# Cross-attention on stacked rows: four heads by 27 keys, numerators and denominators in the projection's layout

## What was changed

Keys are laid out in three chunks of 27 rows (starting at 0, 25 and 50, so that two of the 77 keys' places overlap on either side), and four heads by 27 keys are stacked to 108 rows. Scores, exponentials, values and probabilities use these 108 rows; the exponential is 108 x 384. The values of a head stand at their 32-channel group's columns and are zero elsewhere (`keep`), so the numerators come out in the layout that Wo takes, and a second set of products with `keep` as the weights gives the denominators in the same layout; VectorE takes a reciprocal of 128 x 128 and multiplies. The turns, the copies between them, the reordered Wo and the unread products inside the steps are gone. The four maxima of a step follow one another on VectorE, which now also makes the two casts that GpSimd made. For the stacked values the context is spread into `cx` on GpSimd, and each sequence's values are made in three products and masked by VectorE; those of layer 0 from the ninth on are made two chunks per step inside the steps, those of layer 1 in the drain and behind it. The pipeline is six steps deep, the norm of a sequence is taken for two at a time, and six of layer 1's sixteen blocks of expert weights are turned in the drain. The bias of the output in layer 1 is added by a product of three bfloat16 rows.

```diff
-DEEP = 9
+NC = 3
+KC = 27
+KS = 25
+M = G * KC
+V_EARLY = ((), ((0, 1), (1, 2), (2, 3), (3, 0)), ((4, 6), (5, 7)), ((6, 7),), ((7, 7),))
+DEEP = 6
...
+            def spread(n):
...
+                src = ctxT[:, n % B * KL:(n % B + 1) * KL]
+                pool.tensor_copy(cx[n % UN][:, :, :].rearrange("p c (j k) -> p c j k", j=G), windows(src, 1, G))\
+                    .then_inc(cx_made, 1)
+            SPREADS = {0: (0, 1, 2, 3), 1: (4, 5), 2: (6, 7), 3: (8, 9), 4: (10, 11), 8: (12,), 9: (13,), 11: (14,), 12: (15,),
+                       B + 1: (B, B + 1), B + 2: (B + 2, B + 3), B + 3: (B + 4, B + 5), B + 4: (B + 6, B + 7)}
...
+            def vals(l, b, o):
+                pe.wait_ge(cx_made, B * l + b + 1)
+                for c in range(NC):
+                    ins = v_chunk(l, b, c, o[:, c * D:(c + 1) * D])
+                ins.then_inc(v_made, 1)
...
-                        mm(bank[g][:, 0:G * KL], q_s[b.slot(2)][rows32, :],
-                           kz[rows32, :, b.c * KL:(b.c + 1) * KL]).then_inc(S["sc"].sem, 1)
+                        mm(bank[g][:, 0:NC * M], q_s[b.slot(2)][rows32, :],
+                           kz[rows32, b.c, :, :]).then_inc(S["sc"].sem, 1)
...
+                    for c in range(NC):
+                        for g in range(G):
+                            mm(bank[6][32 * g:32 * g + 32, 0:T], v_s[:, b.c, c, 32 * g:32 * g + 32],
+                               probs[b.slot(2)][g][:, c * T:(c + 1) * T], c == 0, c == NC - 1)
...
+                def weights(b):
+                    for c in range(NC):
+                        for g in range(G):
+                            ins = mm(bank[6][32 * g:32 * g + 32, T:2 * T], keep[:, c, :],
+                                     probs[b.slot(2)][g][:, c * T:(c + 1) * T], c == 0, c == NC - 1)
+                    ins.then_inc(S["pv"].sem, 1)
...
                 def step(s):
+                    if live(b2):
+                        scores_for_max(b2)
                     if live(b3):
+                        values(b3)
                     if live(b1):
                         S["c1"].wait(pe, b1)
+                        mm(bank[5][:, NC * T:NC * T + P], wq[l][:, :], xnT[:, :]).then_inc(S["q"].sem, 1)
+                    if l == 0:
+                        more_values(s, 0)
+                    if live(b3):
+                        weights(b3)
+                    if live_pair(b5):
+                        logits(b5)
...
+                    if l == 0:
+                        more_values(s, 1)
+                    if live(b2):
+                        scores(b2)
+                        turn_max(b2)
+                    if live(b3):
+                        S["rc"].wait(pe, b3)
+                        o = bank[6][:, 2 * T:3 * T]
+                        if l == 1:
+                            mm(o, onesb[0:65, :], bo_3[:, :], True, False)
+                        mm(o, ons[:, :], wo[l][:, :], l == 0, True).then_inc(S["wo"].sem, 1)
+                    if live(b2):
+                        less_max(b2)
+                    if live(s):
+                        S["xn"].wait(pe, s)
+                        tr(bank[4][:, NC * T:NC * T + P], xn[s.slot(2)][:, :], P).then_inc(S["t1"].sem, 1)
...
+                    if live(b2):
+                        maxima(b2)
+                    if live(b3):
+                        rc = S["rc"]
+                        S["pv"].wait(dve, b3)
+                        dve.reciprocal(den[:, :], bank[6][:, T:2 * T]).then_inc(rc.sem, 1)
...
+                        dve.tensor_tensor(ons[:, :], bank[6][:, 0:T], den[:, :], ALU.mult).then_inc(rc.sem, 1)
```

More of the change, by code:

```diff
@@ L144, in build @@
         ctxT = sb("ctxT", [C + 1, B * KL])
[L145 to L148, removed]
+        kz = sb("kz", [P, B, NC, M])
+        cx = [sb(f"cx{r}", [C + 1, NC, M]) for r in range(UN)]
+        v_s = sb("v_s", [M, B, NC, D])
+        room = sb("room", [P, ROOM])
         taken = {"attention": 0, "experts": 0}
@@ L235, in build @@
         onesb = sb("onesb", [P, P], BF16)
-        less = sb("less", [P, G, KL], BF16)
+        less = sb("less", [P, G, KC], BF16)
+        keep = sb("keep", [M, NC, G * HD])
         of_head = sb("of_head", [P, 7 * G])
@@ L361, in steps, with windows, k_of @@
                 more(s)
+        def windows(ap, n, repeat=None):
+            mid = [[KL, n]] if repeat is None else []
+            rep = [] if repeat is None else [[0, repeat]]
+            return bass.AP(ap.tensor, ap.offset, [ap.ap[0], *mid, [KS, NC], *rep, [1, KC]])
+        def k_of(l_rows, j):
+            lo, hi = l_rows.start // KL, l_rows.stop // KL
+            return kz[:, lo:hi, :, j * KC:(j + 1) * KC], hi - lo
         def k_rows(g):
@@ L508, in _ @@
             tell(pool, "rows")
[L509 to L512, removed]
+            link(pool.memset(keep[:, :, :], 1.0))
+            for lo, hi, first in ((0, 1, 0), (1, NC, KC - KS)):
+                part_ = keep[:, lo:hi, :].rearrange("p c (j d) -> p c j d", j=G)
+                fill(part_, [[0, hi - lo], [-KC, G], [0, HD]], -first, 1, ALU.is_ge, 0.0)
+                fill(part_, [[0, hi - lo], [KC, G], [0, HD]], KC - 1, -1, ALU.is_ge, 0.0)
+            tell(pool, "keep")
             link(pool.memset(mhalf[:, :], -0.5))
@@ L521, in _ @@
             link(pool.tensor_tensor(one, two[:, 0, :], two[:, 1, :], ALU.add))
-            link(pool.tensor_scalar(less[:, :, :], one.unsqueeze(2).to_broadcast([P, G, KL]), -1.0, None, ALU.mult))
+            link(pool.tensor_scalar(less[:, :, :], one.unsqueeze(2).to_broadcast([P, G, KC]), -1.0, None, ALU.mult))
             for r in range(2):
@@ L564, in step @@
                 def step(s):
[L565 to L569, removed]
+                    b4, b6, b7 = (s.back(n) for n in (4, 6, 7))
+                    if live_pair(b4):
+                        S["f1"].wait(pool, b4)
+                        rsqrt(S["rs2"], b4, frs[:, :, 1], frs[:, :, 0], fmv[:, :, 1], mhalf[:, 0:2])
+                        S["rs2"].wait(pool, b4)
@@ L570, in step @@
                         for j in range(2):
-                            pool.tensor_scalar(xfa[:, b6.c - 1 + j, 0:D], x[:, seq(b6.back(1 - j))], fmv[:, j, 0:1],
+                            pool.tensor_scalar(xfa[:, b4.c - 1 + j, 0:D], x[:, seq(b4.back(1 - j))], fmv[:, j, 0:1],
                                                frs[:, j, 1:2], ALU.subtract, ALU.mult).then_inc(S["f2"].sem, 1)
[L573 to L579, removed]
+                    if live(s) and s.c % 2 == 0:
+                        rs, of = S["rs1"], Step(s.c + 1)
+                        eps_, r_, q_, nq = (rstd[:, k, :] for k in range(4))
+                        S["ln1"].wait(pool, of)
@@ L597, in step @@
[L597 to L605, removed]
+                    ready = b6 if b6.c == B - 1 else b7
+                    if live_pair(ready) and (ready.c == B - 1) == (ready is b6):
+                        S["f4"].wait(pool, ready, 4)
+                        S["f2"].wait(pool, ready)
+                        scatter(ready, 0)
+                        scatter(ready, 1)
@@ L621, in scatter_tiles @@
                     pool.wait_ge(s_os[l][r], s_os[l].done[r] + 16 * len(range(r, NT, UN)))
-            def more(s):
-                if s == 1:
+            def spread(n):
+                if 4 <= n < VE + 4:
+                    pool.wait_ge(v_made, n - 3)
+                elif VE + 4 <= n < B + 4:
+                    pool.wait_ge(c_made, NC * (n - 3 - VE))
+                elif n >= B + 4:
+                    pool.wait_ge(v_made, VE + n - 3 - B)
+                src = ctxT[:, n % B * KL:(n % B + 1) * KL]
[3 more added lines that the diff above has]
+                       B + 1: (B, B + 1), B + 2: (B + 2, B + 3), B + 3: (B + 4, B + 5), B + 4: (B + 6, B + 7)}
+            def more(s):
+                if s == 0:
+                    hear(pool, "ones")
+                    for g in range(3):
+                        hear(pool, f"ctxS{g}")
+                for n in SPREADS.get(s, ()):
+                    spread(n)
+                if s == 2:
                     constants()
             for l in range(2):
+                steps(attention(l), more if l == 0 else lambda s: None)
                 if l == 0:
-                    steps(attention(0), more)
-                else:
-                    steps(attention(1))
+                    for b in range(8, B):
+                        spread(B + b)
                 end_phase(pool)
@@ L715, in set_up @@
                     keys(0, g, bank[5 + g])
-                hear(pe, "perm")
-                say(tr(bank[3][:, 0:P], wo_perm[:, :], P), "woT")
+                say(tr(bank[3][:, 0:P], w_nat[:, 1, :], P), "woT")
             def more(l):
                 def first(s):
-                    if s < 2:
+                    if s == 0:
                         unread(bank[2][:, :], 4)
[L724 to L739, removed]
@@ L741, in keys_next @@
-                def keys_next(s):
```

(135 more changed lines are left out.)

510 lines of the change are left out of this document (199 added, 311 removed).

## The computation

```python
x = x + tanh(g_xattn[0]) * xattn0(layernorm(x), ctx, Wq, Wkv, Wo)      # softmax(Q K^T / sqrt(8)) V, then Wo
x = x + tanh(g_ffn[0])   * moe0(layernorm(x), gate_w, w1, w2)          # top 2 of 8, gelu
x = x + tanh(g_xattn[1]) * xattn1(layernorm(x), ctx, Wq, bq, Wk, bk, Wv, bv, Wo, bo)
x = x + tanh(g_ffn[1])   * moe1(layernorm(x), Wr, br, W1, b1, W2, b2, gamma, beta)   # top 2 of 8, relu, layer norm
```

## Where the time went without the edit

| | |
|---|---|
| time, median of three | 663.63 us (655.82 to 668.17) |
| profiled execution, its own time | 651.44 us |
| its span | 648.4 us |
| TensorE busy (weight loads beside it) | 557.0 us, 86% (392.3 us) |
| VectorE, ScalarE, GpSimd busy | 302.9, 254.3, 248.4 us |
| mean granted clock of TensorE | 0.736 |
| TensorE's share of the chain that ended last | 72% |
| the four exponentials of a step (77 x 512 each) | 595 ns each, 128 times |
| first and last maximum reduction | start at 18.7 and 487.4 us |

### One profiled run, no edit

The page is one execution under the profiler, slowest core; times in us unless marked ns, Lnnn a source line. Parts: engine busy times, 40 slices in busy tenths (PEclk is TensorE's granted clock), DMA queues, the critical chain, the costliest instruction groups (busy, mean ns, idle before and its releaser), DMA issues.

```text
span 648.4 us, 16541 instructions
## 1 busy us (share of the span) xinstructions
PE 557.0 (86%) x5019; PEld 392.3 (61%) x5020; DVE 302.9 (47%) x1252; ACT 254.3 (39%) x711; POOL 248.4 (38%) x415
## 2 busy tenths in 40 slices
PE   7999999989876899996998997999989589999600
PEld 4565656555545799993455654655555369999600
DVE  4225654233336466663344434433233455666574
ACT  3535542332335344440453332322322156666412
POOL 7212342352463154442213205143144614444546
PEclk9659985575555999999697557555555599999955
DMA  7660000000001122222000000000001112222141
GB/s 248 231 193 2 2 19 9 9 18 14 22 22 45 30 67 67 71 58 61 26 18 17 7 14 26 1 17 18 1 17 50 34 34 63 64 68 65 46 138 57
DMA packets 38668, 31.95 MB, mean 49 GB/s; under 512 B 6982, under 2 KB 32241, under 8 KB 38609
## 3 DMA queue, kind: packets, MB, share of 16 engines
q1 hardware_dynamic: 34065, 21.81, 11.7%
q0 software_dynamic: 4544, 9.38, 4.3%
HBM read 20.22 MB, written 10.95 MB: 48 GB/s over the span
## 4 chain that ended last, share of the span: by engine, by line
PE 72%; DVE 7%; POOL 6%; issue 5%; ACT 3%; another core or an unknown queue 3%; DMA 2%; PEldq 1%; POOLq 1%; DVEq 0%; ACTq 0%; SPq 0%; PEld 0%
PE bank L666 63%; PE bank L669 9%; PEldq L343 1%; DMA o_rows<-room,ids 1%; POOL wa L643 1%; DVE x L1257 1%; POOL xfa L571 1%; DVE stats L1237 1%; POOL xg_rows L559 1%; ACT wa L974 1%; POOL v_x L509 1%; DVE wa L1490 1%; DVE mx L1335 1%; DVE wa L1483 1%
## 5 line engine op out<-in xcount | busy, mean ns | idle before, releaser
L1335 DVE TENSOR_REDUCE mx<-bank 128x4 f32<-128x308 f32 x128 | 56.0, 474 | 147.1 <-PE bank L666 143.2
L615 POOL DMA_INDIRECT o_rows<-room,ids x78 | 77.2, 990 | 107.9 <-issue 43.3
L974 ACT ACTIVATE room<-bank 128x128 bf16<-128x128 bf16 (+1 forms) x174 | 52.0, 299 | 146.8 <-PE bank L669 71.3
L1049 ACT ACTIVATE room<-bank 77x512 f32<-77x512 f32 x128 | 71.5, 595 | 56.6 <-remote 36.3
L666 PE MATMUL bank<-kz,room 32*128 32x308 f32 x256 | 79.0, 651 | 8.5 <-ACT room L1049 5.1
L666 PE MATMUL bank<-room 128*128 128x128 f32 x624 | 83.7, 277 | 2.3 <-issue 1.6
L594 POOL CAST mxp<-mx 128x16 bf16<-128x16 f32 x32 | 6.4, 199 | 206.7 <-DVE mx L1335 206.7
L666 PE MATMUL bank<-wa,room 128*128 x624 | 82.9, 276 | 1.3 <-ACT room L1117 1.1
L666 PEld LDWEIGHTS bank<-room 128*128 128x128 f32 x624 | 75.7, 192 | 5.6 <-ACT room L1122 2.8
L666 PEld LDWEIGHTS bank<-wa,room 128*128 128x128 f32 x624 | 76.1, 192 | 2.0 <-issue 1.9
L559 POOL DMA_INDIRECT xg_rows<-xfa,slots x64 | 63.9, 999 | 19.3 <-issue 18.1
(11 more groups left out here) (187 smaller groups left out, 724.3 us busy)
## 6 DMA issues: line engine op xcount, KB each, us to landing
room<-xg_rows SPq DMA_DIRECT2D x78, 65.0 KB
wa<-in_L_ffn_w SPq DMA_DIRECT2D x1, 2048.0 KB, 9.9
wb<-in_L_ffn_W SPq DMA_DIRECT2D x1, 2048.0 KB, 15.1
ob<-o_rows SPq DMA_DIRECT2D x32, 64.0 KB, 1.9
wb<-o_rows SPq DMA_DIRECT2D x6, 256.0 KB, 4.4
o_rows<-room,ids POOLq DMA_INDIRECT x78
x<-in_x SPq DMA_DIRECT2D x4, 256.0 KB, 4.3
xg_rows<-xfa,slots POOLq DMA_INDIRECT x64
```

Of the source, the lines that this page charges most:

```text
L615: pool.indirect_dma_start(out=o_dram[l], in_=o_sb[t.slot(UN)][:, :], in_offset=None, out_offset=bass.IndirectOffsetOnAxis(ap=ids[t.slot(UN ...
L974: return act.activation(out_, in_, ACT.Copy)
L1049: act.activation(probs[b.slot(2)][g][:, :], bank[g][0:KL, :], ACT.Exp).then_inc(S["ex"].sem, 1)
L1335: dve.tensor_reduce(mx[r][:, G * g:G * g + G], bank[g][:, 0:G * KL].rearrange("p (j k) -> p j k", j=G), AX.X, ALU.max).then_inc(S["mx"].se ...
```

## Timing with the edit

Change in run time: -12.5%.

The changed kernel takes 572.09 us (median of ten, 566.19 to 581.97) where the kernel before takes 662.63 (646.55 to 678.46): a ratio of 0.875, with a 95% interval of 0.866 to 0.885. One kernel's executions differ by some 2% to either side with the clock that they are granted, so the fastest execution stands beside a median, and steps are compared at one clock, where it matters.

What follows compares the result with a forecast made beforehand. The prediction took TensorE to set the pace in the mid-attention stretches, at some 10 us a step. Its terms summed as 663.6 - 8 - 29 - 8 - 5 + 10 = 624 us, with a range of 588 to 664.

Steps and rivals of the forecast that it cites:

- The wider maxima: Layer 0's attention steps: wider maxima products together with two more value chunks add 0.9 us a step.
- TensorE sets the pace: Mid-attention stretches: TensorE, busy over 93% of the time, limits the steps, and work goes slower at a lower granted clock.
- Unread products: Attention steps: removing the four unread products of a step saves 0.9 us of TensorE's time per step.
- Scores and values, a quarter less: Attention steps: twelve products in place of sixteen save 0.5 us a step each for scores and values.
- The denominators: Attention steps: twelve added products, three quarters of the values' row, cost 1.45 us a step.
- The layers: Layer 0 gains 0.5 us a step, 8 us; layer 1 gains 1.45, 23 us, plus 6 by the short bias product.
- Start, drains and copies: Outside full steps: less depth saves 4 us per layer, weight turns in the drain 5; context and masked copies cost 10.
- The rival, a chain through VectorE at 11.5 us a step: Attention steps: maxima, reductions, turn, subtraction, exponentials in one chain; 48 us more, about 710 us; slower by over 2%, chance 0.14.

## Afterwards

### Why the forecast had the side right and the size wrong

The main cause of the measured gain is where the four maxima products of a step stand: the four TensorE products, each on 32 of the array's 128 rows, that give the scores for VectorE's maxima. The changed kernel has them in one block at the head of a step, on four row groups side by side; the kernel before had two pairs with other products between. Moving just these products together in the kernel before, with all else as it was, took it from 661.9 to 623.2 us, 39 of the 90.5 us (34 from fastest to fastest). Splitting them into pairs again in the changed kernel took that from 572.1 to 632.8 us, 61 us, or 50 from fastest to fastest. A block of four took TensorE 1.47 us at the half clock, a single pair 1.40, and these products' time went from 79.0 to 36.0 us over the kernel. The Trainium skill, TensorEngine Tiling (Array Packing), Key Properties, says that different tiles can execute weight loads and matmuls in parallel; the trace agrees, with 1.47 us for four and 1.40 for two.

These times hold two effects. One is TensorE's own time: at one granted clock (the share of full speed that TensorE is given: 1.00 at the full clock, 0.50 at the half), splitting the block made a step 0.94 us longer at the full clock and 1.24 at the half, 30 to 40 us over 32 steps. The other is that the clock itself moved: layer 1 ran at 0.57 in the kernel before and at 0.66 with the block, at 0.81 in the changed kernel and at 0.55 with the pairs split again. What moved it stays open. The other 51 of the 90.5 us, from fewer other products, a shorter pipeline and the clock, no run takes apart.

**"The wider maxima" as a small cost: the step that failed.** The forecast put these products, a little wider than before, together with two more value chunks at 0.9 us a step of added cost in layer 0, and at nothing in layer 1, with no row for them. It counted products and did not look at what stands between them. The kernel before shows a pair of 1.40 us, other products, and again 1.40 us; one block saves 0.75 us a step at the full clock (0.79 + 0.79 - 0.83) and 1.33 at the half one (1.40 + 1.40 - 1.47), 24 to 43 us over 32 steps by TensorE's time alone. So a gain of that size stood in the sum as a cost.

**TensorE sets the pace: right for the kernel before and at the half clock, not at the full one after.** Three steps of layer 0 at the full clock took 21.03 us before, with TensorE busy for 20.89, and 20.06 after, with TensorE busy for 17.94 and VectorE for 16.19: 2.95 us less work on TensorE made them 0.97 us shorter. At the half clock TensorE was busy for 30.94 of 32.51 us after. A further pair of maxima products in the changed kernel's layer 1, delaying no maximum, cost 23 us for 14 steps; at the full clock it cost 0.46 us a step, less than the 0.8 us that it takes, and the rest came with a clock of 0.65 for 0.81.

**Unread products (those that write a bank nobody reads), 0.9 us a step: a gain that was not there.** Leaving them out of the kernel before brought nothing (666.0 us against 661.9): at the half clock a step did get shorter, but in the profiled executions the granted clock fell from 0.70 to 0.57 in layer 0 and from 0.57 to 0.51 in layer 1. Beside the block of maxima, leaving them out cost 14 us (637.5 against 623.2). Put back into layer 1 of the changed kernel, 15.3 us of such products cost 4 us. A term of some 29 us in the forecast's sum was nearly void. Without it the sum would have come to some 652 us, within 2% of the kernel before, so that the side came out right is in part luck.

**Scores and values, a quarter less: too small.** Near the half clock the scores of a step fell from 2.3 us (9.2 us for four steps, at 0.50) to 1.45 (5.8 for four, at 0.54), and the values from 2.65 to 1.5, where a quarter would be 0.6 each. The denominators at 1.35 us were sized well (1.45 forecast). No run here separates what made the twelve products cheaper than three quarters of sixteen; a small part is the clock.

**The layers.** Forecast were 8 us for layer 0's steps and 29 for layer 1's; the profiled executions show 12.3 and 51.4. In layer 1 the average step went from 11.6 to 8.1 us and the clock from 0.57 to 0.81. As means of 0.50 and 1.00 these say that some 149 of 173 us ran at the half clock before and some 46 of 122 after (an estimate). The forecast's sum had no term for that. At one clock a step of layer 0 lost 0.3 us at the full clock and 1.4 at the half (12.32 to 10.96).

**Start, drains and copies.** The forecast had 4 us in each layer for a shorter pipeline, 5 for weights turned in the drain, and 10 against it for the context copies on GpSimd and the masked copies on VectorE. The first sequence leaves attention 17.3 us sooner, two steps earlier in the pipeline. The end of layer 0's attention is 10.4 us longer, but the 10 us set against the copies agree with that by chance: what was added there is TensorE's work, which was busy for 31.59 of 37.12 us after and for 17.79 of 26.73 before. The products for layer 1's values alone went from 7.4 to 21.8 us, three for each sequence in place of one, a term that the forecast put at nothing. The end of layer 1's attention is 4.1 us shorter.

**The rival, a chain through VectorE at 11.5 us a step, did not come, but its parts are there.** The reciprocal takes 956 ns 32 times, and VectorE is busy for 84.8 of layer 1's 122.0 us. The block leaves little slack: put behind the products that make the softmax's numerators, it cost 51 us (622.9 against 572.1), with TensorE's waits for the exponentials at 33.8 us for 20.1 and a lower clock. How much of what the split pairs cost is later maxima is settled for the half clock: two steps of layer 1 with split pairs took 24.06 us, the same two with the block at the head and a further pair behind it 24.07, with TensorE busy for 21.20 and 21.23, so there it is all TensorE's time. At the full clock no two runs separate it.

**What stays open** is what sets the clock. The Trainium skill, TensorE: Matmul & The Clock Gate, Part 1, says that the throttled state is the default and activity releases it. No run here shows what moves it: TensorE was busy for 162.4 of 173.4 us of layer 1 before at 0.57, and for 95.3 of 122.0 us after at 0.81.

### What to carry to other kernels

Products that use a quarter of the array's rows belong next to each other, on as many row groups as there are: here two cost 1.40 us and four 1.47, so a pair paid nearly for four. A forecast should size a group by its busy time and look in the timeline at what interrupts it, not only count the products. And before work taken away is counted as a saving, look at the granted clock with and without it, and compare steps at one clock; a block moved within a step should keep covering the engine that it covered.

### What was not expected of the hardware

The half clock can hold for over 100 us while TensorE is busy nearly all the time: from 402.36 to 508.24 us the kernel before had TensorE busy for 100.6 of 105.9 us at 0.50. Leaving out four dense bfloat16 products a step there made a step in which TensorE never paused 0.96 us shorter at the half clock (13.22 to 12.26 us), and the whole kernel no faster. And two additions to layer 1 came out very differently: 15.3 us of dense 128-row bfloat16 products cost 4 us, with the clock at 0.82, while a pair of float32 products on 32 rows each, at another place of the step, cost 1.3 to 1.6 us a step for 0.8 to 1.4 us of its own, with the clock at 0.65. The long stretch of the kernel before:

```profile
402.36:508.24 105.88, 100.61 (x827) 60.21 (x828) 36.70 (x172) 28.79 (x79) 35.73 (x58) 0.50 0.06 19
```

and without those products:

```profile
471.58:483.84 12.26, 12.26 (x106) 7.67 (x106) 3.93 (x19) 4.16 (x11) 0.42 (x2) 0.50 0.01 1
```
